# Four raw buffers for the feed-forward's weights, the drive's weights made inside the last group of attention 1, and first queries written straight into their stacks

**Profiler page.** How to read it: one execution, slowest core, us unless ns; L and a number is a source line. 1 busy time by engine, 2 the same in 40 slices (tenths; PEclk the granted TensorE clock), 3 DMA queues, 4 the chain that set the end, 5 groups by cost and what they waited for, 6 DMA issues and landing times.

```text
span 615.8 us, 9213 instructions; the slowest of 8 cores (609.4 to 615.8 us)
## 1 busy us (share of the span) xinstructions
PE 546.5 (89%) x3515; PEld 399.9 (65%) x3515; DVE 375.2 (61%) x509; ACT 230.2 (37%) x440; POOL 187.8 (30%) x160
## 2 busy tenths in 40 slices
PE   2799989999999999989999997799789898999572
PEld 2776767677666666755555567799656676767442
DVE  5665757457656666246977974694773464657602
ACT  3432322231111111157777746463203243343320
POOL 1623032005040200020103574340425675885400
PEclk9799999999999999979999999899958999999855
DMA  8458454543459782285966325888869390400001
GB/s 250 148 207 223 156 120 154 121 153 103 155 135 242 229 232 75 72 210 119 234 152 191 92 73 173 255 193 184 243 187 212 73 235 1 138 1 2 10 1 41
DMA packets 49361, 89.22 MB, mean 145 GB/s; under 512 B 4815, under 2 KB 25423, under 8 KB 45149
## 3 DMA queue, kind: packets, MB, share of 16 engines
q1 hardware_dynamic: 49309, 88.55, 52.3%
HBM read 60.58 MB, written 27.93 MB: 144 GB/s over the span
## 4 chain that ended last, share of the span: by engine, by line
PE 58%; DVE 10%; ACT 5%; DMA 4%; issue 2%; POOL 1%; SPq 0%; DVEq 0%; ACTq 0%; POOLq 0%
PE ctx_acc L768 15%; PE att_pair L1307 11%; PE att_outs L1263 10%; PE att_pair L1181 4%; PE ffn_y L1639 3%; ACT att_probs L1091 2%; PE ctx_tops L720 2%; DMA q_w_raw<-wqkv1T 2%; PE ffn_z L1626 2%; DVE att_sums L1111 2%; PE recur_z L2178 2%; DMA k_lo<-ctx_out_lo 2%; PE att_sum_ps L1270 1%; PE out_acc L1389 1%; DVE att_fold L591 1%
## 5 line engine op out<-in xcount | busy, mean ns | idle before, releaser
L1091 ACT ACTIVATE att_probs<-att_pair 128x540 f32<-128x540 f32 x192 | 106.4, 624 | 98.7 <-PE att_pair L1307 96.2
L1307 PE MATMUL att_pair<-att_q_stack,att_k_stack 97*128 97x270 f32 (+2 forms) x512 | 91.8, 311 | 8.1 <-ACT att_probs L1091 6.8
L1307 PEld LDWEIGHTS att_pair<-att_q_stack,att_k_stack 97*128 97x128 f32 (+2 forms) x512 | 71.5, 194 | 35.2 <-ACT att_probs L1091 28.1
L1263 PE MATMUL att_outs<-att_probs,att_v 128*32 128x270 f32 (+1 forms) x768 | 74.1, 410 | 0.0
L1111 DVE TENSOR_TENSOR att_sums<-att_sums,att_probs 128x1080 f32<-128x1080 f32 x46 | 62.7, 1363 | 13.3 <-ACT att_probs L1091 11.0
L1111 POOL TENSOR_TENSOR att_sums<-att_sums,att_probs 128x540 f32<-128x540 f32 x46 | 62.7, 1364 | 23.2 <-ACT att_probs L1091 19.5
L1152 DVE TENSOR_TENSOR kept_x<-kept_x,att_pair 128x540 f32<-128x540 f32 x60 | 43.0, 717 | 34.0 <-PE att_pair L1181 32.2
L1010 POOL MEMSET att_k_stack<- 1x2048 f32 (+1 forms) x14 | 25.5, 1823 | 110.3 <-DMA k_lo<-ctx_out_lo 60.6
L768 PE MATMUL ctx_acc<-ctx_w_hi,ctx_x_hi 128*128 128x512 f32 x128 | 55.1, 431 | 0.0
L768 PE MATMUL ctx_acc<-ctx_x_hi,ctx_w_hi 128*128 128x512 f32 x128 | 53.7, 420 | 0.7 <-DVE ctx_out_lo L576 0.7
L768 PE MATMUL ctx_acc<-ctx_w_hi,ctx_x_lo 128*128 128x512 f32 x128 | 50.3, 393 | 0.0
(11 more groups left out here) (261 smaller groups left out, 991.6 us busy)
## 6 DMA issues: line engine op xcount, KB each, us to landing
k_lo<-ctx_out_lo SPq DMA_DIRECT2D x32, 256.0 KB, 2.7
v<-ctx_out_rows SPq DMA_DIRECT2D x32, 256.0 KB, 2.9
att_k_stack<-k_hi SPq DMA_DIRECT2D x32, 256.0 KB, 6.0
att_v<-v SPq DMA_DIRECT2D x8, 1024.0 KB, 11.9
att_k_stack<-k_hi SPq DMA_DIRECT2D x16, 512.0 KB, 10.8
ctx_x_in<-ctx SPq DMA_DIRECT2D x4, 1024.0 KB, 7.4
k_hi<-ctx_out_hi SPq DMA_DIRECT2D x16, 256.0 KB, 2.6
att_k_stack<-k_lo SPq DMA_DIRECT2D x16, 256.0 KB, 6.4
```

The costliest lines, as they stand in the source:

```text
L1091: act.activation(out, ring[X % len(ring)].rearrange("p (n t) -> p n t", n=2)[:, :, 0:TQ], ACT.Exp, scale=layer.scale).then_inc(self.probs_ ...
L1263: ins = pe.matmul(self.outs[h * HD:(h + 1) * HD, 0:TQ], self.v_sb[:, n % 2, kt, h * HD:(h + 1) * HD], new[:, h * TQ:(h + 1) * TQ], start=( ...
L1307: ins = pe.matmul(ring[X % len(ring)][:, h % 2 * TB:h % 2 * TB + TQ], k_st[s][0:rows, u * P:(u + 1) * P], q_st[s][0:rows, h, :], start=(s ...
```

**Starting point.**

| what | us |
|---|---|
| median of 3 runs | 618.44 |
| the profiled execution's own time | 617.63 |
| its span on the slowest core (cores 609.4 to 615.8) | 615.8 |
| TensorE busy | 546.5 (89%) |
| VectorE, ScalarE, GpSimd busy | 375.2, 230.2, 187.8 |
| feed-forward, first to last matmul | about 368.5 to 429.0 |
| folds of maxima in layer 1 start | 439.8 |
| last low part of attention 1's output done | 568.8 |
| recurrence starts | 584.6 |

**Computes.**

```python
# layer 0: 16 heads of 32
attn = softmax(heads(LN(q_x) @ Wq.T) @ heads(LN(kv_x) @ Wk.T).T * 32**-0.5)
x = q_x + (attn @ heads(LN(kv_x) @ Wv.T)) @ Wo.T + bo
x = x + silu(x @ W1.T + b1) @ W2.T + b2          # 512 -> 2048 -> 512
# layer 1: 8 heads of 64
x = x + mha(LN(x), LN(ctx), W_qkv, b_qkv, W_o, b_o)
U = (LN(x) @ W_in.T + b_in) @ Bmat
s = silu(s @ A.T) + u_t                            # over the tokens
x = x + states @ Cmat + (program_probs.mean(1) @ W_prog.T + b_prog)
```

**Modification.** The feed-forward has four raw buffers; the order of its loads, of the sums for the queries' weights and of two roundings moves. The first queries go from `scaled` directly into the stacks of attention 1, their remaining low parts stand between the folds, and the bias matmuls of a normalisation stand behind the transposes. The drive's weights, gain and bias products are issued in the last group of attention 1 (units 4, 8, 12 of 16) with their VectorE and ScalarE work, instead of behind it. GpSimd copies the probes of the recurrence. Hunks of pure placement in memory are left out.

```diff
     CHUNKS = NQT
+    LOW_AFTER = (1, 3, 5)
+    MAKE_UNIT = 4
...
-        if self.coming is not None and before is None:
-            self.coming.take_weights(act)
+        if before is None:
+            if self.following is not None:
+                self.following.high_ahead(act)
+            if self.coming is not None:
+                self.coming.ask(act)
         self.keep_high(act, KC - 1)
...
-                pool.wait_ge(self.queries.lo_ready, KC)
+                pool.wait_ge(self.queries.lo_ready, KC - 1)
...
-        pe.wait_ge(self.q_loaded[g], self.NQP * self.NH if g == 0 and self.straight(before) else 16 * self.NQP)
+        if g == 0 and self.straight(before):
+            pe.wait_ge(self.q_loaded[0], 1)
+            pe.wait_ge(self.q_high, 1)
+            pe.wait_ge(self.q_low, 2)
+        else:
+            pe.wait_ge(self.q_loaded[g], 16 * self.NQP)
...
             for at in range(self.BEFORE):
                 self.take_fold(dve, at)
+                if self.straight(before) and at in self.LOW_AFTER:
+                    self.queries.low_part(dve, self.LOW_AFTER.index(at) + 1, before)
...
+                if n == KC - 1 and self.coming is not None and before is None:
+                    if u == self.MAKE_UNIT + 3:
+                        self.coming.sum_gain(dve)
+                    if u == self.MAKE_UNIT + 7:
+                        self.coming.centre(dve)
+                    if u == self.MAKE_UNIT + 11:
+                        self.coming.split_low(dve)
...
-        if self.coming is not None and before is None:
-            self.coming.sum_gain(dve)
...
-        multiply_v(KC - 1, KT - 2)
-        if self.coming is not None and before is None:
-            self.coming.make_weights(pe)
-        multiply_v(KC - 1, KT - 1)
+                if n == KC - 1 and self.coming is not None and before is None:
+                    if u == self.MAKE_UNIT:
+                        self.coming.make_weights(pe)
+                    if u == self.MAKE_UNIT + 4:
+                        self.coming.multiply_gain(pe)
+                    if u == self.MAKE_UNIT + 8:
+                        self.coming.multiply_bias(pe)
+        for kt in range(KT - 2, KT):
+            multiply_v(KC - 1, kt)
         multiply_sums(KC - 1)
...
         out = self.out(before)
-        if self.coming is not None and before is None:
-            self.coming.centre(dve)
...
-                if kc == KC // 2 and m == KC // 2 and self.coming is not None and before is None:
-                    self.coming.multiply_gain(pe)
                 for s, (lhsT, rhs) in enumerate(split3(
...
-    SUM_AT, BIAS_AT = 5, 7
-    def __init__(self, nc, part, K, w1_src, w2_src, x, out, top, aside, projection):
+    TOTAL_AT, SUM_AT, BIAS_AT = 6, 8, 10
+    RAW = 4
...
     def load(self, sp, q):
-        wait(sp, self.w_split[q % 2], KC * (q // 2))
         j = q // 2
+        wait(sp, self.w_split[q % 2], KC * (j - 1))
         src = self.w1_src[:, :, j * D:(j + 1) * D] if q % 2 == 0 else self.w2_src[:, j * KC:(j + 1) * KC, :]
...
+        sp.dma_start(self.raw[q % self.RAW][:, :, :], src).then_inc(self.w_loaded[q % self.RAW], 16)
+    def low(self, eng, q, before, parts=range(KC)):
         i, j = q % 2, q // 2
         for k in parts:
-            eng.wait_ge(self.w_rounded, KC * q + k + 1)
-            eng.tensor_tensor(self.w[i][1][j % 2][:, k, :], self.raw[i][:, k, :], self.w[i][0][j % 2][:, k, :].bitcast(F32),
-                              ALU.subtract).then_inc(self.w_split[i], 1)
+            if q == 0 and before is None:
+                eng.wait_ge(self.first_rounded, k + 1)
+            else:
+                eng.wait_ge(self.w_rounded, KC * (q - (before is None)) + k + 1)
+            eng.tensor_tensor(self.w[i][1][j % 2][:, k, :], self.raw[q % self.RAW][:, k, :],
+                              self.w[i][0][j % 2][:, k, :].bitcast(F32), ALU.subtract).then_inc(self.w_split[i], 1)
+    def high(self, act, q):
+        i, j = q % 2, q // 2
+        act.wait_ge(self.w_loaded[q % self.RAW], 16 * (q // self.RAW + 1))
+        wait(act, (self.z_done, self.y_multiplied)[i], KC * (j - 1))
+        for k in range(KC):
+            act.activation(self.w[i][0][j % 2][:, k, :], self.raw[q % self.RAW][:, k, :], ACT.Copy).then_inc(self.w_rounded, 1)
...
         sp.wait_ge(self.projection.w_split, KC)
         self.load(sp, 0)
+        self.load(sp, 2)
         sp.wait_ge(self.projection.attention.scores_ready, self.projection.attention.NP * KT * (KC - 1))
         self.load(sp, 1)
-    def split_first(self, dve):
-        dve.wait_ge(self.projection.attention.scores_ready, self.projection.attention.NP * KT * (KC - 1))
-        dve.wait_ge(self.w_loaded[0], 16)
+    def split_first(self, eng):
+        eng.wait_ge(self.projection.attention.scores_ready, self.projection.attention.NP * KT * (KC - 1))
+        eng.wait_ge(self.w_loaded[0], 16)
         for k in range(KC):
-            dve.tensor_copy(self.w[0][0][0][:, k, :], self.raw[0][:, k, :]).then_inc(self.w_rounded, 1)
-        self.low(dve, 0)
+            eng.tensor_copy(self.w[0][0][0][:, k, :], self.raw[0][:, k, :]).then_inc(self.first_rounded, 1)
+        self.low(eng, 0, None)
+    def high_ahead(self, act):
+        act.activation(self.asked[:, :], self.K.halfpow[:, 0:1], ACT.Silu)
+        self.high(act, 1)
...
-    def load_all(self, sp):
-        for q in range(2, self.NPC):
+    def load_rest(self, sp):
+        sp.wait_ge(self.projection.attention.out_ready, KC)
+        self.load(sp, 3)
+        self.load(sp, 4)
+        sp.wait_ge(self.projection.acc_done, KC)
+        self.queries.load(sp)
+        self.beside.load(sp)
+    def load_last(self, sp):
+        for q in range(5, self.NPC):
             self.load(sp, q)
-            if q == 4:
-                self.beside.load(sp)
-                self.queries.load(sp)
...
         K = self.K
-        def high(q):
-            i, j = q % 2, q // 2
-            act.wait_ge(self.w_loaded[i], 16 * (j + 1))
-            wait(act, (self.z_done, self.y_multiplied)[i], KC * (j - 1))
-            for k in range(KC):
-                act.activation(self.w[i][0][j % 2][:, k, :], self.raw[i][:, k, :], ACT.Copy).then_inc(self.w_rounded, 1)
         for kc in range(KC):
             if before is None:
                 act.wait_ge(self.projection.given, kc + 1)
             act.activation(self.xs[0][:, kc, :], self.x[:, kc, :], ACT.Copy).then_inc(self.x_rounded, 1)
         if before is not None:
-            high(0)
-        else:
-            act.wait_ge(self.w_split[0], KC)
-        high(1)
+            self.high(act, 0)
+            self.high(act, 1)
...
             if f >= self.AHEAD_AT and before is None:
                 if f == self.AHEAD_AT:
-                    act.wait_ge(self.w_split[0], KC * (self.NPC // 2))
+                    act.wait_ge(self.w_split[0], KC * (self.NPC // 2 - 1))
                     self.queries.keep_mean(act)
...
+            self.low(dve, 0, before)
         for f in range(FC):
             if f in self.split_at:
                 q = self.split_at[f]
-                self.low(dve, q, (2, 3) if q % 2 else range(KC))
-            if f == FC // 2 and before is None:
+                if q % 2:
+                    dve.wait_ge(self.w_split[1], KC * (q // 2))
+                self.low(dve, q, before, (2, 3) if q % 2 else range(KC))
+            if f == self.TOTAL_AT and before is None:
                 self.beside.add_up(dve)
             if f == self.SUM_AT and before is None:
...
             dve.bn_aggr(self.mv[:, t, :], self.stats[:, t, :]).then_inc(self.aggregated, 1)
         dve.wait_ge(self.aggregated, NQT)
         dve.tensor_scalar(self.var_eps[:, :], self.mv[:, :, 1], EPS, None, ALU.add).then_inc(self.eps_done, 1)
-        for kc in range(1, KC - 1):
-            low(kc)
         ident = K.ident[0:MQ, 0:MQ].unsqueeze(1).broadcast_to([MQ, NQT, MQ])
         dve.wait_ge(self.rstd_done, 1)
         dve.tensor_tensor(self.diag[:, :, :], ident, self.rstd_cols[:, :].unsqueeze(2).broadcast_to([MQ, NQT, MQ]),
                           ALU.mult).then_inc(self.diag_done, 1)
-        low(KC - 1)
+        for kc in range(1, KC):
+            low(kc)
         dve.wait_ge(self.bias_done, 1)
         self.keep_bias(dve)
         dve.wait_ge(self.rstd_kept, 1)
         for m in range(self.MO):
             dve.wait_ge(self.acc_done, m + 1)
             dve.tensor_tensor(self.scaled[:, m, :], self.acc[m][:, 0:TQ], self.rstd[:, :], ALU.mult).then_inc(self.scaled_done, 1)
-            if m:
-                self.take_low(dve, m - 1, before)
-        self.take_low(dve, self.MO - 1, before)
+            if m == 0:
+                self.take_first(dve, before)
+        for m in range(self.MO):
+            self.take_low(dve, m, before)
     def tensor(self, pe, before=None):
...
         if not self.ahead(before):
             self.make_weights(pe)
             self.multiply_gain(pe)
-        pe.wait_ge(self.mean_kept, 1)
```

(124 more changed lines are left out.)

17 lines of the change are left out of this document (4 added, 13 removed).

**After the run.** Change in run time: -1.2%.

The changed kernel takes 612.35 us against 618.57 us, a ratio of 0.9883 with a 95% interval of 0.9851 to 0.9914: 7.2 us less by the ratio. The two medians are 6.2 us apart; the ratio compares only the runs in which no die was slowed. The profiled execution took 612.34 us with a span of 610.5 us on its slowest core, core 4, which was the slowest before too.

A forecast was written before the change was run, and what follows sets the result against it. The chain setting the end was taken to run through feed-forward (TensorE's pace, with holes), layer 1's first queries and the drive hand-over: 7.9 - 0.3 + 1 + 2.5, about 11 us, less 1, giving 608.5 us, between 604 and 614.

The forecast's parts named there:

- the first term: Feed-forward: waits and slow clock there to come back, 7.9 us won.
- The drive term: Hand-over from attention 1 to the drive: 2.7 and 2.2 us won, 2.7 back, probe copy 0.3; net 2.5 us won.
- The queries term: First queries of layer 1: 0.79 us of bias matmuls and 0.7 us of stack waits go, store delayed; net 1 us won.
- the 2% that was held likeliest: Whole kernel: time within 2% of before, chance 0.7; faster by over 2% 0.26, slower 0.04.
- The feed-forward term: Feed-forward: 3.6 us VectorE wait and 1.6 us clock loss back whole, 2.7 of 3.4 us ScalarE waits; 7.9 us won.
- the first hole: Feed-forward: VectorE sits at its fifth step for query weights, 13.54 us in flight; TensorE waits.
- the 1.6 laid to the clock: Feed-forward: after the first hole the clock falls to 0.68 for 5 us; the 1.6 us lost comes back whole.
- The delay ahead of the last keep: End of attention 0: rounding put ahead of the last keep delays the projection by about 0.3 us.
- the way to a slower kernel: Layer 1 queries: low parts store 4 us later, group 1 loads late, saturated queue delays keys; 620 us, slower 0.04.
- 2.7 us were counted for the matmuls: Last group of attention 1, TensorE 97% busy: moved bias, weights and 0.49 us gain matmuls cost 2.7 us back.
- The probe copy: Drive: copying the probes beside VectorE gives 0.3 us.
- for new small waits: Whole kernel: 1 us taken off the summed gain of about 11 us as allowance for new small waits.

**Why the forecast came close, and where its steps missed.**

The forecast was 608.5 us, some 10 us less; 6.2 us came by the medians and 7.2 by the ratio. The size of the first term was right, its mechanism only in part. The drive term missed. The queries term missed in the profiled execution and came near its forecast in others. The change is 1.2%, within the 2% that was held likeliest.

**Main cause.** The gain is the feed-forward, 59.95 to 51.5 us, 8.45 us on the median core, and most of it comes from weight pieces that are under way earlier. With the four buffers kept, but each piece issued only when the one two before it was split, the feed-forward took 56.5 us: 5.0 us are the issue times alone. That is the least they are worth, for some pieces still went out earlier than before.

The other 3.45 us lie with what else the change does there, and two parts of them are seen:
- TensorE's wait for the first block of h fell from 1.7 to 0.5 us. ScalarE loaded Silu's table (1.28 us) and rounded the second piece (2.2 us) between the first hidden block and its activation, and now does both while attention 0 ends.
- With the pieces issued late the granted clock was 1.00 (the 2.4 GHz level) on all cores all the same. Before, every core spent part of the stage at the 1.2 GHz level: 0.68 in the mean of 395 to 400 us on core 4, behind the 3.6 us wait, and 0.50 in 390 to 395 us on core 0. Outside TensorE's waits the feed-forward took 52.3 us (56.5 less 4.2) in place of 54.0 (59.95 less 6.0).

Neither was taken away by itself. On the table the trace agrees with the Trainium skill, "ScalarE: Activation LUTs", section "What ACT_TABLE_LOAD costs", which states about 1283 ns for the load. The drain of about 1380 ns that it adds is not in this trace, where the next activation starts at 372.94 us, 0.01 us after the load's end; here the measured 1.28 us is what the load took.

**The feed-forward term, 7.9 us, measured 8.45.** The prediction laid the first hole to VectorE, standing at its fifth step for the query weights, and counted the move of that sum to step 8 among the cures. That step failed. With that move alone, two buffers kept, the feed-forward took 59.05 us and the kernel 0.9989 of before (0.9970 to 1.0009); with four buffers and the sum back at step 5 it took 51.5 us all the same. When the weights of the queries stopped holding VectorE, ScalarE was found waiting 5.0 and 4.2 us at the pieces of the second layer, and TensorE waited 6.3 us in smaller holes. The trace of the kernel before shows the same waits of ScalarE already, 4.66 and 5.90 us on core 4. The last waiter in a row of waits was taken for the cause.

The sizes did fit for the change as a whole: on core 4 the two groups of waits fell by 3.0 and 2.9 us (3.6 to 0.6 and 3.4 to 0.5) for the 3.6 and 2.7 forecast, and the rest of the stage by 1.8 us (53.1 to 51.3) for the 1.6 laid to the clock. That the clock came back was right, 1.00 in 395 to 400 us against 0.68, and it gives time. With the sum moved alone it was 1.00 through the whole feed-forward on core 0, where TensorE waited 5.7 us against 5.5 and the stage took 58.1 us against 59.5. On core 3 it waited 6.8 us against 6.6, and the stage took 59.1 against 59.7. What that move left in place was the waits.

**The delay ahead of the last keep, 0.3 us.** TensorE waits 0.2 us for the last low part on core 4 and 0.5 us on core 0, where it did not before, so the term is of the right size. The stretch up to the last matmul of the projection cannot show it: it differs by 3 us among kernels that are alike in it.

**The queries term, 1 us won, measured 1 us lost in the profiled execution.** The stage up to the first fold product is 1.6 us shorter, as reckoned (bias matmuls out of the way, stacks written directly). But the stage behind it grew from 20.5 to 23.15 us. The low parts are spread over six folds, so the store left at 437.0 us, 6.2 us after the first fold product at 430.8; before it was 442.0 and 439.8, 2.2 us. TensorE then waited 2.2 us for the queries of group 1 and 2.7 us for the row of maxima. The row goes out 6 us after a transfer of 1 MB on the same queue, took 5.18 us and landed at 454.4 us, when those values had just landed (443.2 + 10.9 = 454.1). The prediction named this chain as the way to a slower kernel and gave it about 0.5 us in the sum.

How much the chain costs varies. Before, the stage took 20.5 or 20.6 us on every core; in the changed kernel it took 20.4 to 25.0, and in four further executions with the same code in this stage its median was 21.1 to 22.15. So the chain cost 0.6 to 2.65 us and the term came out between 1 us won, as forecast, and 1.05 lost. With the low parts after the first three folds the stage is 20.35 us and the kernel 608.84 us, ratio 0.9841.

**The drive term, 2.5 us won, measured nothing.** From the first scores to the recurrence both kernels take the same, 104.95 + 7.7 + 1.3 + 10.7 = 124.65 us before and 124.7 after. Three steps failed.
- Behind attention it was reckoned that the projection had 1.5 us left at 568.8 us. TensorE was still multiplying the blocks before, which the gain product stood in: 18 matmuls came after it, 2.26 us. The stage fell by 1.4 us (7.7 to 6.3), not 2.7.
- In the last group 2.7 us were counted for the matmuls. On top of them TensorE stood 1.5 us for the gain sum and 0.4 us for an exponential. The sum's three two-input operations take 3.2 us there, 1061 ns in the mean, against 352 ns behind attention, where GpSimd has no additions to make. They are not alike: the first, at 545.34 us, falls between two of GpSimd's additions and takes 0.36 us; the second and third, at 545.72 and 547.16 us, fall into them and take 1.41 and 1.44 us. GpSimd on core 4 (start us, us, instruction, idle before):

```profile
543.88 1.34 POOL L1114 TENSOR_TENSOR att_sums<-att_sums,att_probs 128x540 f32<-128x540 f32 x1 [0.22 <-ACT att_probs L1091]
545.64 2.80 POOL L1114 TENSOR_TENSOR att_sums<-att_sums,att_probs 128x540 f32<-128x540 f32 x2 [0.43 <-ACT att_probs L1091]
```

  So the rows point to contention with GpSimd, though the additions were not taken away by themselves. With the product two units later the wait is gone and the stretch 1.55 us shorter. The Trainium skill, "GPSIMD Engine Reference", section "Key points", names the interfaces to SBUF that GpSimd shares with VectorE and the contention with operations of two SBUF inputs. The trace agrees with it by these 1.41 and 1.44 us against 0.36.
- The probe copy was put at 0.3 us. With the whole drive work put back behind attention and the other edits kept, the last stage takes 9.6 us against 10.7 before, 1.1 us less. On core 4 the copy's 0.61 us has left the chain, and GpSimd's power of the variance takes 0.88 us in place of 1.35 now that VectorE's low parts stand behind it; that second part was not in the sum. The changed kernel takes 10.1 us there, at a lower granted clock (last section).

With the drive work put back, the stretch from the first scores to the recurrence takes 123.15 us: the move costs 1.55 us rather than saving anything, 1.05 of them in the stages that hold the moved work.

**The sum.** 8.45 from the feed-forward, less 1.05 from the queries (1.6 - 2.65), 0 from the drive, is 7.4 us; the ratio gives 7.2. That they agree so closely is partly luck, as the 2.65 varies by 2 us from one execution to the next. The 1 us taken off "for new small waits" was too little: on core 4 they came to 4.9 us ahead of the scores and 1.9 in the last group, though waits on VectorE shrank beside the first (that stage is 3.0 us longer there, 23.6 against 20.6).

**What to carry to other kernels.**

When one wait on a chain of loads looks like the cause, ask what the engines beside it wait for in the same microseconds: moving the one waiter won 0.9 us here, moving the transfers earlier 5.0 or more. Filler work goes into a full stretch only where its operands are ready; beside GpSimd's additions a VectorE operation of 0.36 us took 1.4 us here, and its consumer must be put that much later. A store that feeds a later load is on the path by way of the queue behind it, so what spreads its last producer over other work should be judged by when the store leaves.

**What was not expected of the hardware.**

With the gain product two units later the stage from the drive's transposes to the recurrence takes 9.5 us on two cores and 10.4 or 10.6 on the other six; in the changed kernel it takes 9.7 to 10.5. It goes with the granted clock. The timeline of TensorE on core 4 (start us, us, instruction, idle before), first in the changed kernel, then with the low parts after the first folds:

```profile
573.75 1.35 PE L1843 MATMUL drive_turned<-drive_diag,kept_ones 90*128 90x90 f32 x6 [2.59 <-DVE drive_diag L1821]
574.82 1.25 PE L1851 MATMUL drive_acc<-drive_x_lo,drive_w_hi 128*128 128x270 f32 x4
```

```profile
566.62 0.90 PE L1843 MATMUL drive_turned<-drive_diag,kept_ones 90*128 90x90 f32 x6 [2.59 <-DVE drive_diag L1821]
567.31 0.75 PE L1851 MATMUL drive_acc<-drive_x_lo,drive_w_hi 128*128 128x270 f32 x4
```

The same ten matmuls behind the same wait of 2.59 us take 2.3 us (573.75 to 576.07) and 1.4 us (566.62 to 568.06). The windows give the clock, 0.51 from 574 to 577 us (about the 1.2 GHz level) and 0.99 from 565 to 568 us (about 2.4 GHz):

```profile
574.00:577.00 3.00, 2.07 (x10) 1.75 (x9) 1.57 (x6) 0.66 (x2) 0.00 (x0) 0.51 0.00 0
```

```profile
565.00:568.00 3.00, 1.38 (x10) 1.24 (x10) 1.70 (x6) 0.40 (x1) 0.87 (x1) 0.99 0.00 0
```

Why the clock fell in one and held in the other stays open. It makes about 1 us of a core's time that no edit of the kernel accounts for. The 10.7 us of the kernel before are another matter: there the same ten matmuls took 1.4 us, and the longer stage is the work named above.
